# Two blocks of column products moved in TensorE's order, and two more fillers, in a six-layer local-attention stage

## The chip, the cores and the metric

The kernel runs on one Trainium2 chip, on all 8 cores at once, each with its own sequence of 128 tokens of 128 features. The time is that of the slowest core in microseconds (us) of device time; several executions are taken and the median is given. A profile is one execution, recorded instruction by instruction on the slowest core.

Each core has five engines that run their own instruction streams in order and meet through semaphores: TensorE (PE in the rows; PEld is its loading of weights), VectorE (DVE), ScalarE (ACT), GpSimd (POOL) and SyncE (SP), which here only issues DMAs. The banks of PSUM, the memory into which TensorE writes, are `ps[0]` to `ps[7]`.

## The reference, cut to what matters

The whole computes three stages with residuals around them: eight linear-attention blocks, one gated cross-attention, and six layers of local attention with a feed-forward part. The change lies in the last stage, whose layer is this:

```python
def attn_layer(x, Wqkv, qs, ksc, Wo):          # 16 heads of 64
    q, k, v = split_heads(x @ Wqkv)
    q, k = l2norm(q) * qs, l2norm(k) * ksc
    q, k = rotary(q), rotary(k)                 # q grows, k shrinks with the position
    sim = q @ k.T * 8                           # only keys at most 32 back
    return merge_heads(softmax(sim) @ v) @ Wo

def ffn_layer(x, g, bln, W1, b1, W2, b2):
    xn = (x - mean(x)) / sqrt(var(x) + 1e-5) * g + bln
    a, gate = split(xn @ W1 + b1, 2)
    return a * gelu(gate) @ W2 + b2

for i in range(6):
    x = attn_layer(shift_tokens(x), ...) + x
    x = ffn_layer(shift_tokens(x), ...) + x
```

`shift_tokens` moves the upper 64 features by one token.

## The kernel before, in words

Everything stays in SBUF for the whole run; the weights of a layer (`w3`) come by DMA two layers ahead, released by the semaphore `f3_ps` at a layer's last matmul. The values' and output's weights are multiplied together beforehand (`wvo`), so that attention's weighing lands straight in the layer's output.

A layer goes over four quads of heads (t = 0 to 3). For each quad:

- `queries_keys` and `values` project the shifted tokens `xs`. ScalarE squares the queries and keys and fetches the values (`fetch_v`, semaphore `v_sb`).
- VectorE sums the squares and multiplies by the rotary tables; GpSimd makes the inverse norms with powers (line 990) and rotates quads 0 and 1, VectorE adds and normalises the keys of quads 2 and 3 (lines 854, 860, semaphore `qkn_dve`).
- `turn_qk` transposes queries and keys on TensorE (line 416) and ScalarE copies them out (`fetch_qk`, line 621, semaphore `turn_sb`).
- `scores` (line 423) waits for the exponentials of the quad two before (`exp_sb`), which free its two PSUM banks, then runs `FILL_S[t]` fillers (`keep_clock`, line 247: matmuls of 512 columns in bf16 whose result is not read), two matmuls that write the window's mask (line 431), waits for `turn_sb` and runs eight matmul instructions for the scores (line 438).
- VectorE takes the maxima (line 869) and makes the offsets (line 872, semaphore `off_ready`), ScalarE the exponentials and their sums (`exps`, line 630), VectorE divides by the sums (`normalise_p`, lines 878 and 880, semaphore `pn_ready`).
- `turn_p` transposes these attention weights (line 416), ScalarE copies them out (`fetch_p`, line 640), and `weigh` multiplies them with the values (line 452) into `ps[0]`, on top of the residual `xa` (line 491).

After the four quads come the layer norm and the feed-forward part. The norm's bias goes through W1 separately: `w1_columns` (line 456) multiplies the 128-wide column blocks of W1 with the one bias column. Each call makes three products of one column, which are six weight loads and six matmul instructions on line 461, and counts up `cols3_ps`. Line 909 on VectorE is the only reader, behind the end of the last weighing (`av_ps`).

The order on each engine is written out by hand in that engine's `layer`. On TensorE the first three column products stand ahead of the scores of quad 2, behind a wait for all four fetches of values, since they write into the bank of the last values; the other three stand ahead of the scores of quad 3. ScalarE's order in this part is: `exps(0)`, `fetch_v(3)`, `fetch_qk(2)`, `exps(1)`, `fetch_qk(3)`, `exps(2)`, `fetch_p(0)`, `exps(3)`, `fetch_p(1)`, `fetch_p(2)`, `fetch_p(3)`. VectorE's is: `maxima(1)`, `add(3)`, `normalise_k(3)`, `maxima(2)`, `normalise_p(0)`, `maxima(3)`, `normalise_p(1)`, `normalise_p(2)`, `normalise_p(3)`.

Of the kernel before, what the change touches and what calls it, by code (L numbers as in the profile page):

```python
# [35 lines left out]

FILL_V0, FILL_V, FILL_O, FILL_LN = 2, 4, 1, 7
FILL_FOLD = 2
FILL_S = [0, 0, 1, 1]
FILL_BACK, FILL_CTX, FILL_QF, FILL_LF, FILL_DD, FILL_CT, FILL_GN = 3, 5, 1, 4, 9, 1, 5  # L40
FILL_XMS, FILL_LN3, FILL_XNF, FILL_UU, FILL_XS = 2, 2, 1, 1, 2

# [46 lines left out]
def ln_layer(n):  # L89
    return LN_LOC + 1 + n  # L90
# [20 lines left out]
def program(nc, A):  # L111
    ctx = ExitStack()
    with ctx:
# [5 lines left out]
        def sem(name):  # L119
            if name not in sems:  # L120
                sems[name] = ctx.enter_context(nc.semaphore(name))
            return sems[name]
# [114 lines left out]
        def _(pe):  # L237
# [5 lines left out]
            def keep_clock(n, bank):  # L243


                for _ in range(n):
                    pe.matmul(ps[bank][:, :].rearrange("p (h t) -> p h t", h=4), ident_h[:, :],  # L247
                              ident_h[:, :].unsqueeze(1).to_broadcast([128, 4, 128]), start=True, stop=True)
# [135 lines left out]
            def queries_keys(l, t):  # L384

                if t == 0:
                    at = W_QK + 256
                    pe.matmul(ps[KQ_BANKS[0]][:, 0:256], xs[:, :], w3[l % SLOTS][:, at:at + 256], start=True, stop=True)\
                        .then_inc(sem("k0_ps"), 1)
                    pe.matmul(ps[KQ_BANKS[1]][:, 0:256], xs[:, :], w3[l % SLOTS][:, W_QK:W_QK + 256], start=True, stop=True)\  # L390
                        .then_inc(sem("qk_ps"), 1)
                    return
                if t == 2:
                    pe.wait_ge(sem("k0_ab_ready"), l + 1)
                if t == 3:
                    pe.wait_ge(sem("ab_ready"), 2 * (QUADS * l + 2))
                pe.matmul(ps[(t + 1) % 2][:, :], xs[:, :], w3[l % SLOTS][:, W_QK + 512 * t:W_QK + 512 * t + 512],  # L397
                          start=True, stop=True).then_inc(sem("qk_ps"), 1)
# [11 lines left out]
            def turning(l, key, parts, ready, count):  # L410
                m = turn_at[key]
                if m >= 2:
                    pe.wait_ge(sem("turn_sb"), NT * l + m - 1)
                pe.wait_ge(ready, count)
                for c, part in enumerate(parts):
                    t = pe.transpose(ps[2 + m % 2][:, 128 * c:128 * c + 128], part, ident)  # L416
                t.then_inc(sem("turn_ps"), 1)

            def turn_qk(l, t):
                turning(l, ("qk", t), [a3[t][:, 2 * i:2 * i + 2, :].rearrange("p a e -> p (a e)") for i in range(4)],  # L420
                        sem("qkn_pool" if t < 2 else "qkn_dve"), 2 * l + t % 2 + 1)

            def scores(l, t):

                if t == 1:
                    pe.wait_ge(sem("v_sb"), QUADS * l + 3)
                if t >= 2:
                    pe.wait_ge(sem("exp_sb"), QUADS * l + t - 1)
                keep_clock(FILL_S[t], S_BANKS[t % 2][0])
                for b in S_BANKS[t % 2]:  # L430
                    pe.matmul(ps[b][:, 0:256].rearrange("p (j k) -> p j k", j=2), ident_h[:, :],
                              winmask_h[:, :].unsqueeze(1).to_broadcast([128, 2, 128]), start=True, stop=False,
                              skip_group_check=True)
                pe.wait_ge(sem("turn_sb"), NT * l + turn_at["qk", t] + 1)
                for j in range(2):
                    for p in range(2):
                        f = slice(64 * p, 64 * p + 64)
                        m = pe.matmul(ps[S_BANKS[t % 2][p]][:, S * j:S * j + S], qkt[t % 2][f, j, :], qkt[t % 2][f, 2 + j, :],  # L438
                                      start=False, stop=True, skip_group_check=True)
                m.then_inc(sem("s_ps"), 1)  # L440

            def turn_p(l, t):
                turning(l, ("p", t), [p3[t][:, h, :] for h in range(4)], sem("pn_ready"), QUADS * l + t + 1)
# [12 lines left out]
            def w1_columns(l, first):  # L456


                for c in range(first, first + 3):
                    at = W_G3 + (DI if c >= 3 else 0) + 128 * (c % 3)  # L460
                    pe.matmul(ps[X_BANK][:, C_COLS + c:C_COLS + c + 1], w3[l % SLOTS][:, at:at + 128], par3[:, l, Q_B:Q_B + 1],  # L461
                              start=True, stop=True, skip_group_check=True).then_inc(sem("cols3_ps"), 1)

            def layer(l):
                w = w3[l % SLOTS]
                pe.wait_ge(sem(f"w3_in{l}"), 16)
                pe.wait_ge(sem("xs_lo"), l + 1)
                pe.wait_ge(sem("xs_hi"), l + 1)
                queries_keys(l, 0)
                pe.wait_ge(sem("xa_ready"), l + 1)  # L470
                queries_keys(l, 1)
                queries_keys(l, 2)
                values(l, 0)
                values(l, 1)
                queries_keys(l, 3)
                turn_qk(l, 0)
                values(l, 2)
                scores(l, 0)
                turn_qk(l, 1)
                values(l, 3)  # L480
                scores(l, 1)
                turn_qk(l, 2)
                pe.wait_ge(sem("v_sb"), QUADS * (l + 1))
                w1_columns(l, 0)
                scores(l, 2)
                turn_qk(l, 3)
                w1_columns(l, 3)
                scores(l, 3)

                pe.wait_ge(sem("ab_ready"), 2 * QUADS * (l + 1))  # L490
                pe.matmul(ps[0][:, 0:S], ident, xa[:, :], start=True, stop=False)
                turn_p(l, 0)
                turn_p(l, 1)
                weigh(l, 0)
                turn_p(l, 2)
                weigh(l, 1)
                turn_p(l, 3)
                weigh(l, 2)
                weigh(l, 3)

                keep_clock(FILL_XMS, 4)
                pe.wait_ge(sem("xms_lo"), l + 1)
                pe.wait_ge(sem("xms_hi"), l + 1)
                pe.transpose(ps[X_BANK][:, 0:D], xms[:, :], ident).then_inc(sem("x_ps"), 1)
                keep_clock(FILL_LN3, 4)
                pe.wait_ge(sem("ln_v_ready"), ln_layer(l) + 1)
                pe.transpose(ps[5][:, 0:S], mv[:, 0:1].to_broadcast([128, 128]), ident).then_inc(sem("mean_ps"), 1)

                last = l == LAYERS - 1
                pe.wait_ge(sem("xmid_ready"), l + 1)  # L510
                if last:
                    pe.matmul(ps[0][:, 0:D], xmid[:, :], ident, start=True, stop=False)
                else:
                    pe.matmul(ps[0][:, 0:S], ident, xmid[:, :], start=True, stop=False)
                pe.wait_ge(sem("ln_rstd"), ln_layer(l) + 1)
                pe.transpose(ps[6][:, 0:S], ln_r[:, 0:1].to_broadcast([128, 128]), ident).then_inc(sem("r_ps"), 1)
                keep_clock(FILL_XNF, 4)
                if last:
                    pe.matmul(ps[0][:, 0:D], ones_row[:, :], rows[:, R_B2:R_B2 + D], start=False, stop=False)
                pe.wait_ge(sem("xnf_ready"), l + 1)  # L520
                for half, banks in ((DI, (2, 3, 4)), (0, (6, 7, 5))):
                    for (o, m), b in zip(DI_CHUNKS, banks):
                        pe.matmul(ps[b][0:m, 0:S], w[:, W_G3 + half + o:W_G3 + half + o + m], xnf[:, :],
                                  start=True, stop=True).then_inc(sem("g3_ps" if half else "a3_ps"), 1)
                keep_clock(FILL_UU, X_BANK)
                for c, (o, m) in enumerate(DI_CHUNKS):
                    pe.wait_ge(sem("uu_ready"), 3 * l + c + 1)
                    down = w[0:m, W_D3 + D * c:W_D3 + D * c + D]
                    up = uu3[0:m, c, :]
                    mm_ = pe.matmul(ps[0][:, 0:S], up if last else down, down if last else up, start=False, stop=(c == 2))  # L530
                mm_.then_inc(sem("f3_ps"), 1)
                if not last:
                    keep_clock(FILL_XS, X_BANK)

            for l in range(LAYERS):
                layer(l)
# [581 lines left out]
```

## Time and profile before

| | |
|---|---|
| median of 3 runs | 311.22 us (310.79 to 311.27) |
| the profiled execution's own time | 311.01 us |
| its span, first to last instruction, slowest core | 309.2 us |
| spans of the eight cores | 308.3 to 309.2 us |
| busy: TensorE matmul, weight loads | 264.8 us (86%), 176.2 us (57%) |
| busy: ScalarE, VectorE, GpSimd | 180.5 us (58%), 169.0 us (55%), 109.6 us (35%) |

The six layers take the last 181 us of the span. A busy share is an average: TensorE's 86% holds the fillers (57.6 us of the page's busy time) and overlapping, pipelined matmuls, whose ends are modelled. In the rows below, a time at the left is the start in us from the span's start, the next number is the duration of the group (or the time from its first start to its last end), `x6` the count, and brackets give the idle time of the engine before it and what ended it. A line 416 row is a turning; what it reads tells which: `wf` queries and keys, `dd`, `cc`, `ct` and `p` the weights of quads 0, 1, 2 and 3.

### The profile page before, as it was taken

What the parts mean: (1) busy time and instruction counts of PE and PEld (TensorE: products, weight loads), DVE (VectorE), ACT (ScalarE), POOL (GpSimd) and SP (SyncE); (2) the same over time, 40 slices, a digit from 0 to 9 for tenths busy, and PEclk for the clock granted to TensorE, in tenths of its full rate; (3) what the DMA queues carried; (4) which work ended last, traced back from release to release, by engine and by line L of the source; (5) the groups of instructions that cost most, each with busy time, mean ns of one, the idle gap of its engine ahead of it and who ended that gap; (6) DMA issues with size and microseconds to landing.
All of it is one profiled execution on the core that took longest, in us unless ns stands there. A gap on an engine that the chain in (4) does not pass through costs nothing.

```text
span 309.2 us, 4841 instructions; the slowest of 8 cores (308.3 to 309.2 us)
## 1 busy us (share of the span) xinstructions
PE 264.8 (86%) x1709; PEld 176.2 (57%) x1709; DVE 169.0 (55%) x497; ACT 180.5 (58%) x455; POOL 109.6 (35%) x181
## 2 busy tenths in 40 slices
PE   1998887989889888697999799889988998899886
PEld 1564553666657644345754675566457646764674
DVE  2324434334343335697469737863876387549743
ACT  1344533467666631269656946785588557756863
POOL 1212313223222110395029404920591079008800
PEclk9999999999999999999999999999999999999999
DMA  6999980021343000000022003100500050000000
GB/s 127 293 339 268 323 298 0 2 90 50 136 136 138 2 0 1 0 2 0 3 89 118 1 2 143 63 2 1 200 9 1 2 206 1 2 1 0 2 1 8
DMA packets 4634, 23.66 MB, mean 77 GB/s; under 512 B 897, under 2 KB 1793, under 8 KB 3073
## 3 DMA queue, kind: packets, MB, share of 16 engines
q1 hardware_dynamic: 4610, 23.36, 22.6%
q8 instruction: 13, 0.21, 0.3%
q14 instruction: 11, 0.09, 0.1%
HBM read 23.29 MB, written 0.07 MB: 76 GB/s over the span
## 4 chain that ended last, share of the span: by engine, by line
PE 44%; POOL 21%; DVE 12%; ACT 11%; issue 8%; DMA 2%; SPq 0%; POOLq 0%; DVEq 0%; ACTq 0%
PE ps L247 7%; PE ps L452 6%; POOL inv L990 6%; POOL wf L1011 5%; PE ps L416 3%; PE ps L308 3%; ACT dd L630 3%; PE ps L278 2%; PE ps L313 2%; POOL wf L1015 2%; POOL ln_r L942 2%; PE ps L461 2%; PE ps L438 2%; ACT L673 2%; POOL inv L1000 2%
## 5 line engine op out<-in xcount | busy, mean ns | idle before, releaser
L247 PE MATMUL ps<-ident_h 128*128 128x512 bf16 x198 | 57.6, 388 | 0.7 <-DVE gv L806 0.5
L942 POOL TENSOR_TENSOR ln_r<-mv,minus_half 128x1 f32<-128x1 f32 x25 | 13.7, 549 | 125.3 <-DVE mv L692 125.3
L990 POOL TENSOR_TENSOR inv<-ss,minus_half 128x4 f32<-128x4 f32 x42 | 42.1, 1021 | 1.0
L247 PEld LDWEIGHTS ps<-ident_h 128*128 128x128 bf16 x198 | 19.4, 108 | 13.4 <-issue 1.9
L452 PE MATMUL ps<-pt,w 128*128 128x128 f32 x192 | 25.1, 279 | 0.0
L407 PE MATMUL ps<-wvo,xs 128*128 128x512 f32 x48 | 23.6, 593 | 0.0
L452 PEld LDWEIGHTS ps<-pt,w 128*128 128x128 f32 x192 | 23.2, 191 | 0.2
L847 DVE TENSOR_TENSOR wf<-ps,tabs 128x512 f32<-128x512 f32 x36 | 23.0, 680 | 0.0
L869 DVE TENSOR_REDUCE mx<-ps 128x2 f32<-128x256 f32 x48 | 18.0, 418 | 7.4 <-PE ps L438 7.4
L727 DVE TENSOR_TENSOR yy<-act,ps 128x128 f32<-128x128 f32 x16 | 4.6, 288 | 30.6 <-ACT act L568 21.1
L397 PE MATMUL ps<-w,xs 128*128 128x512 f32 x36 | 19.6, 627 | 2.0 <-DVE wf L836 2.0
L565 ACT ACTIVATE hh<-ps,par 128x128 f32<-128x128 f32 x32 | 9.1, 368 | 18.9 <-PE ps L308 18.9
L621 ACT ACTIVATE qkt<-ps 128x512 f32<-128x512 f32 x24 | 14.4, 599 | 9.1 <-PE ps L416 9.1
L640 ACT ACTIVATE pt<-ps 128x512 f32<-128x512 f32 x24 | 14.4, 601 | 7.6 <-PE ps L416 7.6
L416 PE MATMUL ps<-cst,wf 128*128 128x128 f32 x96 | 15.2, 281 | 3.6 <-DVE wf L860 2.2
L438 PE MATMUL ps<-qkt 64*128 64x128 f32 x192 | 17.2, 297 | 0.0
L608 ACT ACTIVATE w<-ps 128x512 f32<-128x512 f32 x18 | 10.7, 597 | 10.7 <-PE ps L397 10.7
L613 ACT ACTIVATE w<-ps 128x512 f32<-128x512 f32 x24 | 14.3, 598 | 4.4 <-PE ps L407 4.4
L416 PEld LDWEIGHTS ps<-cst,wf 128*128 128x128 f32 x96 | 10.5, 140 | 9.6 <-issue 6.3
L241 PE MATMUL ps<-cst,xn 128*128 128x128 f32 x19 | 6.4, 335 | 11.0 <-DVE xn L697 11.0
L554 ACT ACTIVATE ekq<-ps,minus_one 128x128 f32<-128x128 f32 x16 | 5.1, 364 | 17.8 <-PE ps L289 17.8
L438 PEld LDWEIGHTS ps<-qkt 64*128 64x128 f32 x192 | 12.6, 186 | 5.0 <-issue 5.0
(200 smaller groups left out, 595.9 us busy)
## 6 DMA issues: line engine op xcount, KB each, us to landing
w<-in_w_dram SPq DMA_DIRECT2D x6, 1557.0 KB, 8.7
wf<-in_wf_dram SPq DMA_DIRECT2D x6, 1024.0 KB, 5.9
w<-in_w_dram SPq DMA_DIRECT2D x7, 768.0 KB, 14.7
w<-in_w_dram SPq DMA_DIRECT2D x1, 576.0 KB, 6.1
qks<-in_qk_scale_dram SPq DMA_DIRECT2D x1, 384.0 KB, 19.7
cst<-in_consts_dram SPq DMA_DIRECT2D x1, 320.0 KB, 7.1
w<-in_w_dram SPq DMA_DIRECT2D x1, 192.0 KB, 4.8
tok<-in_x_dram SPq DMA_DIRECT2D x1, 64.0 KB, 2.1
```

The source lines that it names most:

```text
L247: pe.matmul(ps[bank][:, :].rearrange("p (h t) -> p h t", h=4), ident_h[:, :], ident_h[:, :].unsqueeze(1).to_broadcast([128, 4, 128]), star ...
L397: pe.matmul(ps[(t + 1) % 2][:, :], xs[:, :], w3[l % SLOTS][:, W_QK + 512 * t:W_QK + 512 * t + 512], start=True, stop=True).then_inc(sem("q ...
L407: pe.matmul(ps[V_BANKS[t]][:, :], xs[:, :], wvo[:, l, 4 * t:4 * t + 4, :].rearrange("p h f -> p (h f)"), start=True, stop=True).then_inc(s ...
L416: t = pe.transpose(ps[2 + m % 2][:, 128 * c:128 * c + 128], part, ident)
L438: m = pe.matmul(ps[S_BANKS[t % 2][p]][:, S * j:S * j + S], qkt[t % 2][f, j, :], qkt[t % 2][f, 2 + j, :], start=False, stop=True, skip_grou ...
L452: m = pe.matmul(ps[0][:, 0:S], v3[:, 4 * t + i, :], pt3[t % 2][:, i, :], start=False, stop=(t == QUADS - 1 and i == 3))
L621: act.activation(qkt[t % 2][:, :, :], ps[2 + m % 2][:, :].rearrange("p (c s) -> p c s", c=4), ACT.Copy)\
L847: dve.tensor_tensor(dst[t][:, :, :].rearrange("p (c h) e -> p c h e", c=2), bank, tabs[:, l, i, :, :].unsqueeze(2).to_broadcast([128, 2, 4 ...
L869: st.mark(dve.tensor_reduce(mx3[t][:, p, :], scores, AX.X, ALU.max))
L942: pool.tensor_tensor(ln_r[:, :], mv[:, 1:2], minus_half[:, :], ALU.pow).then_inc(sem("ln_rstd"), 1)
L990: pool.tensor_tensor(inv3[t][:, h], ss3[t][:, h], minus_half[:, :].to_broadcast([128, 4]), ALU.pow)\
L1011: pool.tensor_tensor(a3[t][:, :, :].rearrange(HALVES, a=2), a3[t][:, :, :].rearrange(HALVES, a=2), b3[t][:, :, :].rearrange(HALVES, a=2)[: ...
```

## The change

On TensorE, the wait for the values and the first three column products move from ahead of the scores of quad 2 to behind the scores of quad 3, ahead of the residual's matmul. The other three move from ahead of the scores of quad 3 to between the first and the second turning of the attention weights. The fillers ahead of the scores of quads 2 and 3 become two each, in place of one. No other engine's program changes, and no product is left out.

```diff
-FILL_S = [0, 0, 1, 1]
+FILL_S = [0, 0, 2, 2]
...
                 values(l, 3)
                 scores(l, 1)
                 turn_qk(l, 2)
+                scores(l, 2)
+                turn_qk(l, 3)
+                scores(l, 3)
                 pe.wait_ge(sem("v_sb"), QUADS * (l + 1))
                 w1_columns(l, 0)
-                scores(l, 2)
-                turn_qk(l, 3)
-                w1_columns(l, 3)
-                scores(l, 3)
 
                 pe.wait_ge(sem("ab_ready"), 2 * QUADS * (l + 1))
                 pe.matmul(ps[0][:, 0:S], ident, xa[:, :], start=True, stop=False)
                 turn_p(l, 0)
+                w1_columns(l, 3)
                 turn_p(l, 1)
                 weigh(l, 0)
```

## Rows read from the trace of the kernel before

**Rows 1.** Span and mean granted clock of the slowest core.

```profile
core 2: 309.2 us, clock 0.999
```

**Rows 2.** The chain that ended last, third layer and on: start, duration, what.

```profile
203.01 0.56 PE ps L461 x6
...
208.66 0.96 PE ps L452 x8
...
230.28 0.83 PE ps L461 x6
```

**Rows 3.** Timeline of the third layer, TensorE's matmuls and weight loads.

```profile
200.49 0.83 PE L461 MATMUL ps<-par,w 128*128 128x1 f32 x6 [0.43 <-ACT w L613]
...
201.71 0.71 PE L438 MATMUL ps<-qkt 64*128 64x128 f32 x8
...
202.74 0.75 PEld L461 LDWEIGHTS ps<-par,w 128*128 128x128 f32 x6
...
203.33 0.18 PEld L247 LDWEIGHTS ps<-ident_h 128*128 128x128 bf16 x1
...
203.44 0.38 PE L247 MATMUL ps<-ident_h 128*128 128x512 bf16 x1
...
203.65 0.38 PE L431 MATMUL ps<-winmask_h,ident_h 128*128 128x256 bf16 x2
...
203.96 0.52 PEld L438 LDWEIGHTS ps<-qkt 64*128 64x128 f32 x8 [0.21 <-issue]
...
204.60 0.30 PEld L491 LDWEIGHTS ps<-xa,cst 128*128 128x128 f32 x2
...
204.82 0.47 PEld L416 LDWEIGHTS ps<-cst,dd 128*128 128x128 f32 x4
...
206.70 0.63 PE L416 MATMUL ps<-cst,cc 128*128 128x128 f32 x4 [1.17 <-DVE cc L880]
...
207.95 0.47 PEld L416 LDWEIGHTS ps<-cst,ct 128*128 128x128 f32 x4
...
208.46 0.97 PEld L452 LDWEIGHTS ps<-pt,w 128*128 128x128 f32 x8
```

**Rows 4.** Timeline of the third layer, ScalarE.

```profile
199.75 0.20 ACT L630 ACTIVATION_READ_ACCUMULATOR dd<-ps,off,inv 128x1 f32 x1
...
200.32 0.61 ACT L621 ACTIVATE qkt<-ps 128x512 f32<-128x512 f32 x1
...
202.45 0.24 ACT L630 ACTIVATION_READ_ACCUMULATOR cc<-ps,off,inv 128x1 f32 x1
...
203.05 0.60 ACT L621 ACTIVATE qkt<-ps 128x512 f32<-128x512 f32 x1 [0.36 <-PE ps L416]
...
205.57 0.60 ACT L640 ACTIVATE pt<-ps 128x512 f32<-128x512 f32 x1 [0.16 <-PE ps L416]
...
206.06 0.45 ACT L630 ACTIVATE p<-ps,off,inv 128x128 f32<-128x128 f32 x1
...
207.80 0.61 ACT L640 ACTIVATE pt<-ps 128x512 f32<-128x512 f32 x1
```

**Rows 5.** Timeline of the third layer, VectorE and GpSimd.

```profile
200.11 2.99 POOL L990 TENSOR_TENSOR inv<-ss,minus_half 128x4 f32<-128x4 f32 x3
...
201.18 0.42 DVE L860 TENSOR_TENSOR wf<-wf,inv 128x256 f32<-128x256 f32 x1 [0.33 <-POOL inv L990]
...
202.47 0.76 DVE L869 TENSOR_REDUCE mx<-ps 128x2 f32<-128x256 f32 x2 [0.87 <-PE ps L438]
...
205.87 0.69 DVE L880 TENSOR_TENSOR cc<-cc,ri 128x512 f32<-128x512 f32 x1
```

**Rows 6.** Timeline of the last layer, ScalarE and TensorE's weight loads.

```profile
297.18 0.61 ACT L640 ACTIVATE pt<-ps 128x512 f32<-128x512 f32 x1
...
297.48 0.47 PEld L416 LDWEIGHTS ps<-cst,ct 128*128 128x128 f32 x4
...
297.92 0.41 PEld L452 LDWEIGHTS ps<-pt,w 128*128 128x128 f32 x3
```

## The prediction, before the change was run

> **What bounds the kernel now.** First the spans of the cores: they lie within 0.9 us of each other, and the slowest has a granted clock of 0.999, the higher of the two levels, 2.4 GHz [rows 1], so nothing has to be put down to a disturbed core. Then the chain that ended last: through the six layers it runs mostly along the in-order queues, and in every layer it passes both blocks of column products (line 461) and then the second weighing (line 452) [rows 2]. Read that way the change takes two blocks, 0.83 + 0.56 = 1.39 us a layer, off the chain. So I went to the timeline of one layer (the third; its first block stands at 200.49 and the fourth layer's at 230.28, a period of 29.8 us, and all six show the same order) and read TensorE [rows 3], ScalarE [rows 4], and VectorE with GpSimd [rows 5] side by side, to find every place where two arrivals are close.
>
> There is such a place: the weighing of quad 1, weigh(1). TensorE loads its first weights at 208.46 [rows 3]. ScalarE's fetch_p(1), which it waits for, ends at 207.80 + 0.61 = 208.41 [rows 4], 0.05 before. TensorE itself would have been free at 208.39: the turning of quad 2 ahead of it begins to load at 207.95 [rows 3], and the same turning needs 0.44 to the next load where nothing else is awaited (297.48 to 297.92) [rows 6]. So weigh(1) is released by ScalarE, with 0.07 us between it and TensorE's own queue. The printed chain gives the place to TensorE, because matmul ends are modelled and reach 208.66 [rows 2]. A gain counts only as far as both arrivals move; a loss on either counts nearly in full.
>
> ScalarE's arrival hangs on one thing: fetch_p(0), exps(3) and fetch_p(1) run back to back, starting at 205.57, 206.06 and 207.80, and fetch_p(0) starts after 0.16 us of idle ended by TensorE's turning of quad 0 [rows 4]. TensorE's turn_p(0) is thus on the path, through ScalarE.
>
> **Scores of quad 2: earlier, but not what decides.** Before, ScalarE's fetch_v(3) releases the first column block (idle 0.43 before it), and the scores load at 201.71 [rows 3]. Without the block they need exps(0), done at 199.95, and fetch_qk(2), done at 200.32 + 0.61 = 200.93 [rows 4]. The two fillers hide there: behind exps(0) they and the masks would be through at 199.95 + 0.90 = 200.85 (the 0.90 is worked out below), before 200.93. With 0.05 for the release the scores start at 200.98, 0.73 earlier. VectorE's maxima follow 0.76 behind a start of scores (201.71 to 202.47), so at 201.74, after the normalising of the keys that ends at 201.60; the offset behind them starts at 202.60, when the second of GpSimd's three powers (200.11 + 2/3 of 2.99 = 202.10) is done [rows 5]. turn_qk(3) needs the same keys and is done long before ScalarE wants it: exps(1) ends at 202.45 + 0.24 = 202.69, so fetch_qk(3) starts near 202.6 in place of 203.05, losing its 0.36 of idle, and exps(2), which before ended 0.16 ahead of 205.57, at 205.41, ends 0.47 earlier, near 204.94 [rows 4].
>
> **Scores of quad 3: released by exps(1).** Their fillers stand behind the wait for exps(1), 202.69. From there: 0.05 to the weight load (as weigh(1) above), 0.11 to the first filler's matmul (203.33 to 203.44), 0.21 for each of two fillers (203.44 to 203.65), 0.31 from the masks to the scores (203.65 to 203.96) [rows 3]: 0.05 + 0.11 + 0.42 + 0.31 = 0.89, about 0.90. The scores start at 203.59, 0.37 earlier than 203.96. The second filler is exposed here: with one they would start at 203.38, since fetch_qk(3) is in by 203.2. No row shows a filler released by ScalarE. Lower bound 0.79 (the 0.11 hidden in the wait), upper 0.99 (0.14 for the release, as from VectorE's 206.56 to TensorE's 206.70 [rows 3, 5]). I take 0.90, from the rows of the same forms.
>
> **The first column block in its new place.** It now stands between scores(3) and xa, so ahead of turn_p(0). The wait for v_sb in front of it is long met. Its price is six weight loads: from its first load to the next block's is 202.74 to 203.33 = 0.59 [rows 3]. Lower bound 0.56, its share of the chain [rows 2]; upper bound 0.83, its busy time in the first place [rows 3], which holds the latency of its last matmul. I take 0.59, since here too other loads run right up to the block. Behind it are xa (0.64 after the scores' load, 203.96 to 204.60), turn_p(0) (0.22 later, 204.82) and the fetch (205.57) [rows 3, 4], unchanged in length: 1.61 in all. So fetch_p(0) starts at 203.59 + 0.59 + 1.61 = 205.79: **0.22 later** than 205.57, though the scores were 0.37 earlier. ScalarE has exps(2) done at 204.94 and then idles 0.85 in place of 0.16.
>
> **From there to the end of the layer.** exps(3) starts at 206.06 + 0.22 = 206.28; its offset is not late (0.37 earlier, by scores(3)). fetch_p(1) ends at 208.41 + 0.22 = 208.63, weigh(1) loads at 208.68. What is queued behind it, turn_p(3) and the last two weighings, is one TensorE queue to the layer's residual, norm and next xs, and shifts with it.
>
> **The second column block** is costed at nothing. VectorE's normalising of quad 1 moves with scores(3) from 205.87 to 205.50, so turn_p(1) could start at 206.70 - 0.37 = 206.33. turn_p(0) loads from 204.82 + 0.22 = 205.04 for 0.47, the block takes 0.59: TensorE is free at 206.10. The block lies in the former idle of 1.17 before turn_p(1) [rows 3]. Were that cover gone, nothing would follow at first: weigh(1) now has its TensorE side ready at 208.39 - 0.37 = 208.02, 0.66 before ScalarE. Line 909, the only reader of all six columns, waits behind the last weighing.
>
> **A rule weighed.** Both old placings show 0.58 to 0.59 for the block, with loads in the order of the program [rows 3]. The Trainium skill (TensorE: Matmul & The Clock Gate, Part 2) says that the queue pulls weight loads ahead of running matmuls, while matmuls stay in program order. The second half speaks against this change: independent products ahead of a turning hold it up. The first half, taken to its end, is the rival below that ends faster, at 309.0.
>
> **The sum.** Layers 0 to 4: +0.22 each, 1.10. In the last layer weigh(1) is released by TensorE at 297.92, while fetch_p(1), ended at 297.18 + 0.61 = 297.79, would have allowed 297.84 [rows 6]: 0.08 is absorbed, +0.14. Together +1.24 us. The profiled execution took 311.01, so 312.25; the median of the runs shown is 0.21 above that one: 312.46, called **312.4**. By the bounds, fetch_p(0) shifts by 0.79 - 0.90 + 0.56 - 0.37 = +0.08 to 0.99 - 0.90 + 0.83 - 0.37 = +0.55 a layer, 311.6 to 314.4.
>
> **Rivals.** About 0.2% (0.62 us, 0.10 a layer) is what a measurement of this kernel can tell from no change.
> - *Faster: the column weights load under other work.* If the six loads go ahead under the scores or the waits, the block costs next to nothing, fetch_p(0) moves by -0.37, and both arrivals at weigh(1) move together: 6 x 0.37 = 2.2 us, 309.0. It decides once the block costs under 0.37 - 0.10 = 0.27. For it: the printed chain, which counts both blocks as path. Against: 0.58 to 0.59 twice, even behind a wait of 0.43 [rows 3]. Chance 0.08.
> - *A draw: scores(3) gain more than I give them.* If one filler's 0.21 vanishes into the wait for exps(1), or the block costs under 0.47, the shift is 0 to 0.1: 311.2 to 311.8. For it: at the scores of quad 2 the fillers do vanish. Against: at quad 3 ScalarE is the later one by 0.35, and fillers follow its signal. Chance 0.20.
> - *Much slower:* the block at its upper price, 0.83: the shift is 0.46, 311.2 + 5 x 0.46 + 0.38 = 313.9. Against: its 0.83 is latency of one-column matmuls, which the next loads ran under. Chance 0.10.
> - The forecast, +0.10 to +0.4 a layer: 0.62.
>
> Faster 0.08, same 0.20, slower 0.72. The range 311.1 to 313.6 takes in the forecast's own (311.8 to 313.6) and the draw, and leaves out the faster rival and most of the dearest.
>
> **What the changed profile would show.** In the third layer: no idle of TensorE for fetch_v(3); scores(2) about 0.7 earlier; fetch_qk(3) without idle; scores(3) 0.9 behind the end of exps(1); six loads of line 461 between scores(3) and xa; ScalarE idle 0.7 to 0.9 before fetch_p(0), in place of 0.16; TensorE's idle before turn_p(1) down from 1.17 to about 0.3, and a new idle of some 0.6 before weigh(1), ended by ScalarE; a period of 30.0 us. The forecast is wrong if fetch_p(0) comes no later against the layer's start, or if weigh(1) is no longer what ScalarE releases.

## The result: 0.6% slower, and the profile after

The changed kernel takes 312.77 us in the median (312.41 to 314.25, 9 executions) against 311.22 (310.79 to 311.76, 9 executions). The ratio is 1.0061, 95% interval 1.0048 to 1.0073, or +1.90 us (1.49 to 2.27); the medians alone lie 1.55 us apart. The forecast was 312.4, slower, by +1.24 us. The measured time lies inside the forecast's range and in its direction, and the added time was forecast about a third too small. All ratios and medians below leave out executions in which a die was held at a lower clock.

First the layers. Of the chain that ended last, the starts of the second to the last layer's projections, in the kernel before,

```profile
158.33 0.68 PE ps L388 x2
...
188.13 0.68 PE ps L388 x2
...
217.93 0.68 PE ps L388 x2
...
277.50 0.68 PE ps L388 x2
```

and in the changed one:

```profile
158.93 0.68 PE ps L388 x2
...
188.94 0.68 PE ps L388 x2
...
218.95 0.68 PE ps L388 x2
...
278.97 0.68 PE ps L388 x2
```

The third layer takes 30.01 us where it took 29.80. The four layers from the second to the fifth take 120.04 against 119.17, 0.22 more each. The first layer (30.17 against 29.95) also has +0.22. From the last layer's start to the end of the span (310.8 and 309.2) it is 31.83 against 31.70: +0.13. In the layers the change costs 1.2 us, with the shares that the forecast gave.

The third layer starts 0.81 later here, so 0.81 is to be taken off each time below to compare it with before. TensorE's weight loads, answering to [rows 3]:

```profile
201.79 0.52 PEld L438 LDWEIGHTS ps<-qkt 64*128 64x128 f32 x8 [0.43 <-ACT qkt L621]
202.53 0.42 PEld L416 LDWEIGHTS ps<-cst,wf 128*128 128x128 f32 x4 [0.22 <-issue]
203.55 0.11 PEld L247 LDWEIGHTS ps<-ident_h 128*128 128x128 bf16 x2 [0.60 <-ACT cc L630]
203.78 0.31 PEld L431 LDWEIGHTS ps<-winmask_h,ident_h 128*128 128x128 bf16 x2
204.31 0.52 PEld L438 LDWEIGHTS ps<-qkt 64*128 64x128 f32 x8 [0.21 <-issue]
204.95 0.74 PEld L461 LDWEIGHTS ps<-par,w 128*128 128x128 f32 x6
205.61 0.30 PEld L490 LDWEIGHTS ps<-xa,cst 128*128 128x128 f32 x2
205.84 0.47 PEld L416 LDWEIGHTS ps<-cst,dd 128*128 128x128 f32 x4
206.28 0.75 PEld L461 LDWEIGHTS ps<-par,w 128*128 128x128 f32 x6
207.02 0.42 PEld L416 LDWEIGHTS ps<-cst,cc 128*128 128x128 f32 x4
...
209.48 0.97 PEld L452 LDWEIGHTS ps<-pt,w 128*128 128x128 f32 x8 [0.71 <-ACT pt L640]
```

And the matmuls of the two fillers of quad 3, which start together with their loads:

```profile
203.55 0.61 PE L247 MATMUL ps<-ident_h 128*128 128x512 bf16 x2 [0.36 <-ACT cc L630]
```

ScalarE, answering to [rows 4]:

```profile
203.25 0.24 ACT L630 ACTIVATION_READ_ACCUMULATOR cc<-ps,off,inv 128x1 f32 x1
203.35 0.64 ACT L621 ACTIVATE qkt<-ps 128x512 f32<-128x512 f32 x1
...
206.58 0.60 ACT L640 ACTIVATE pt<-ps 128x512 f32<-128x512 f32 x1 [0.84 <-PE ps L416]
207.08 0.45 ACT L630 ACTIVATE p<-ps,off,inv 128x128 f32<-128x128 f32 x1
...
208.82 1.10 ACT L640 ACTIVATE pt<-ps 128x512 f32<-128x512 f32 x2
```

And VectorE, answering to [rows 5]:

```profile
205.07 0.76 DVE L869 TENSOR_REDUCE mx<-ps 128x2 f32<-128x256 f32 x2 [0.68 <-PE ps L438]
...
206.21 0.69 DVE L880 TENSOR_TENSOR cc<-cc,ri 128x512 f32<-128x512 f32 x1
```

The reader is to see three things. The scores of quad 3 start 0.46 earlier (204.31 - 0.81 = 203.50, from 203.96), and VectorE with them (206.21 - 0.81 = 205.40, from 205.87): this is the gain. Then the six loads of line 461 stand between those scores and the residual, and fetch_p(0) comes at 206.58 - 0.81 = 205.77, 0.20 later than 205.57, after 0.84 us of idle ScalarE. And weigh(1), which both sides reach, now has its weight loads waiting 0.71 for ScalarE (209.48 - 0.81 = 208.67, from 208.46).

That leaves 0.7 us of the 1.9 outside the layers. The experiments look for both.

### The profile page after: what moved, and what is told of

It reads as the page before. It is cut to its first block, busy times and chain, and to the rows that moved or that the text cites. A ratio compares the mean times of both kernels' runs of the same rounds, so it can differ in the third digit from the quotient of the medians.

```text
span 310.8 us, 4865 instructions; the slowest of 8 cores (309.1 to 310.8 us)
## 1 busy us (share of the span) xinstructions
PE 271.8 (87%) x1721; PEld 178.8 (58%) x1721; DVE 169.1 (54%) x497; ACT 179.3 (58%) x455; POOL 109.7 (35%) x181
## 4 chain that ended last, share of the span: by engine, by line
PE 40%; POOL 21%; ACT 19%; DVE 9%; issue 8%; DMA 1%; SPq 0%; POOLq 0%; ACTq 0%; DVEq 0%
PE ps L247 8%; POOL inv L990 6%; POOL wf L1011 5%; PE ps L452 5%; PE ps L308 3%; ACT cc L630 3%; ACT dd L630 3%; ACT p L630 3%; PE ps L278 2%; PE ps L313 2%; POOL wf L1015 2%; POOL ln_r L942 2%; ACT L673 2%; POOL inv L1000 2%; PE ps L255 2%
## 5 line engine op out<-in xcount | busy, mean ns | idle before, releaser
L247 PE MATMUL ps<-ident_h 128*128 128x512 bf16 x210 | 62.4, 401 | 2.2 <-ACT cc L630 2.1
L1011 POOL TENSOR_TENSOR wf<-wf 128x512 f32<-128x512 f32 x12 | 15.3, 1272 | 0.4
```

Source lines behind the costliest of these rows:

```text
L1011: pool.tensor_tensor(a3[t][:, :, :].rearrange(HALVES, a=2), a3[t][:, :, :].rearrange(HALVES, a=2), b3[t][:, :, :].rearrange(HALVES, a=2)[: ...
```

## The experiments

**The theory** (called the turning theory): each layer's end is set by when TensorE releases fetch_p(0), so a column block ahead of the first turning costs its length, and the second filler of quad 3 costs its 0.21 behind exps(1). **Rivals:** the layer is set by TensorE's amount of work (two fillers more, wherever things stand); the printed chain, VectorE into the second turning, sets it; fillers hide behind waits. Each ratio is to the kernel before, timed on the same chip.

**The changed kernel again.**

> The changed kernel as it is, timed again beside the kernel before. The turning theory (each layer's fetch_p(0) on ScalarE comes 0.22 us later, because the first column block stands ahead of the first turning): layers 0 to 4 have a period of 30.01 us, as in its first profile, the last layer +0.13, so 1.2 us of the difference arise in the layers, and whatever else the total shows lies ahead of the first layer and should vary from run to run: a ratio between 1.003 and 1.006. If the change also costs something outside the layers, the ratio stays at 1.006 and the first layer starts later on the median core.

Ratio 1.0067 (1.0046 to 1.0088); periods 30.0 us, the last layer 310.3 - 278.44 = 31.86. In the layers it is as before, but the ratio is above the 1.003 to 1.006 that I had left room for (its interval still reaches into that range), and the first layer does not start later: over the eight cores its first loads stand at 127.5 to 128.3, in the kernel before at 127.4 to 128.3. So in this execution the rest is not ahead of the layers. It lies outside the span: an execution's own time less its longest span is 1.74 to 1.85 us in each of 16 executions of the kernel before (mean 1.79), and 1.79, 2.07, 2.99, 3.10 and 3.16 here. The nine first executions of the changed kernel go from 1.75 to 3.68, mean 2.30. This was in neither theory; two kernels further down are for it.

**Fillers back to one, blocks as changed**, against the changed kernel.

```diff
-FILL_S = [0, 0, 2, 2]
+FILL_S = [0, 0, 1, 1]
```

> Both column blocks as in the changed kernel, fillers back to one each. Turning theory: the second filler delays the scores of quad 3 by 0.21 behind exps(1), so without it fetch_p(0) comes 0.21 earlier than in the changed kernel, at the place of before: period 29.80 us, ratio to before 1.000. Rival, the blocks' move alone costs (0.22 a layer from the first block, the fillers hide behind the waits as they do at quad 2): period 30.01, ratio 1.004 or more. Rival, the printed chain (VectorE's normalising into the second turning sets the end): the scores come 0.6 earlier than before, period near 29.3, ratio 0.99.

Ratio 0.9999 (0.9989 to 1.0008), period 29.79, time outside the span 1.79. The whole loss in the layers is thus the second filler; the move of the blocks alone gains nothing and costs nothing. The third layer starts 0.42 earlier here than in the kernel before (187.71, from 188.13). The block and the wait can be read off its third layer:

```profile
202.86 0.52 PEld L438 LDWEIGHTS ps<-qkt 64*128 64x128 f32 x8 [0.21 <-ACT qkt L621]
203.51 0.74 PEld L461 LDWEIGHTS ps<-par,w 128*128 128x128 f32 x6
...
205.14 0.60 ACT L640 ACTIVATE pt<-ps 128x512 f32<-128x512 f32 x1 [0.62 <-PE ps L416]
```

With one filler the scores are held by fetch_qk(3), no longer by the fillers, and ScalarE still idles 0.62 before fetch_p(0) behind the block. Against the layer's start the scores come at 202.86 + 0.42 = 203.28, 0.68 earlier than before, and the period has not moved: this speaks against the printed chain, by which 0.6 less on VectorE's side would have brought the period near 29.3.

**Fillers alone, in the order of before.**

```diff
-FILL_S = [0, 0, 1, 1]
+FILL_S = [0, 0, 2, 2]
```

> The order of before, only the fillers two each. Turning theory: here both sets of fillers stand on TensorE's path, since the first block waits for fetch_v(3) and everything behind it runs without idle up to the first turning: fetch_p(0) 2 x 0.21 = 0.42 later, period 30.2 us, 2.5 us in all, ratio 1.008. Rival, fillers hide behind waits: ratio 1.000 to 1.002. Rival, TensorE's amount of work: as the changed kernel, 1.004 to 1.006.

Ratio 1.0091 (1.0078 to 1.0104), period 30.22 to 30.24: +0.43, twice 0.21. In this order nothing hides a filler; the same two cost 0.22 in the changed order, where those of quad 2 hide behind fetch_qk(2). A filler has no price of its own; its place has one. A theory by the amount of work would have given both orders the same.

**Both blocks behind the first turning, fillers two each**, against the changed kernel.

```diff
                 scores(l, 3)
-                pe.wait_ge(sem("v_sb"), QUADS * (l + 1))
-                w1_columns(l, 0)
...
                 turn_p(l, 0)
+                pe.wait_ge(sem("v_sb"), QUADS * (l + 1))
+                w1_columns(l, 0)
                 w1_columns(l, 3)
```

> Fillers two each as in the changed kernel, but both column blocks between the first and the second turning, so that nothing but the residual stands ahead of the first. Turning theory: fetch_p(0) comes 0.6 to 0.67 earlier than in the changed kernel and 0.4 earlier than before, VectorE's side is also 0.4 earlier, and both blocks fit before the second turning: period 29.35 to 29.45 us, ratio 0.992 to 0.994. Rival, TensorE's amount of work sets the layer (two fillers more, 0.42 us): the order makes no difference, period 30.0, ratio 1.004 to 1.006. In between, if the two blocks together hold up the second turning: period 29.5 to 29.8.

Ratio 0.9934 (0.9921 to 0.9947), period 29.32, just under the 29.35 to 29.45 that I expected, and 0.69 a layer less than the changed kernel with the same instructions. The block's place ahead of the first turning is worth its whole length; the amount of work, the same in both, does not set the layer. The time outside the span is 2.30 to 2.73 us in its four executions, which is why the ratio is nearer to 1 than the periods (6 x 0.47 = 2.8 us) say.

**One block at a time, fillers one each**, against the kernel before. The second block alone moved to between the turnings:

```diff
                 turn_qk(l, 3)
-                w1_columns(l, 3)
                 scores(l, 3)
...
                 turn_p(l, 0)
+                w1_columns(l, 3)
```

> Order and fillers of before, only the second column block moved to between the first and the second turning. Turning theory: scores of quad 3 are then held by fetch_qk(3), which ends at 203.65 in the third layer of before, so they start 0.26 earlier, and with them fetch_p(0) and VectorE's side: period 29.53 us in place of 29.79, 1.6 us in all, ratio 0.995. Rival, TensorE's amount of work sets the layer: period 29.79, ratio 1.000.

Period 29.52, as expected, but a ratio of 0.9971 (0.9959 to 0.9984), less gain than 0.995. The cores show where it went: the median core's span fell by 1.5 us (308.41 to 306.86, means over the executions), the slowest core's only by 1.0 (309.06 to 308.07). In the profiled execution two cores have 308.2 and 308.6 us where the others have 306.4 to 307.2. The slowest, in stretches of the last layer (busy time of PE, PEld, DVE, ACT, POOL with counts, granted clock, DMA):

```profile
292.00:293.00 1.00, 1.00 (x12) 1.00 (x11) 0.83 (x4) 1.00 (x5) 0.00 (x0) 1.00 0.00 0
293.00:294.00 1.00, 0.26 (x3) 0.20 (x3) 0.86 (x3) 1.00 (x5) 0.00 (x0) 1.00 0.02 8
294.00:295.00 1.00, 1.00 (x6) 1.00 (x7) 0.61 (x1) 1.00 (x7) 0.00 (x0) 0.54 0.00 0
295.00:296.00 1.00, 1.00 (x7) 1.00 (x7) 0.87 (x2) 0.54 (x2) 0.00 (x0) 0.50 0.00 0
296.00:297.00 1.00, 1.00 (x6) 1.00 (x6) 0.00 (x0) 0.00 (x0) 0.00 (x0) 0.50 0.00 0
297.00:298.00 1.00, 1.00 (x9) 1.00 (x8) 0.00 (x0) 0.50 (x1) 0.00 (x0) 0.75 0.00 0
298.00:299.00 1.00, 1.00 (x11) 1.00 (x11) 0.00 (x0) 0.19 (x2) 0.00 (x0) 1.00 0.00 0
```

TensorE's granted clock fell from 2.4 to 1.2 GHz behind a stretch in which the engine was idle for three quarters of a microsecond, and the weighings ran at half speed for some 3 us. The idle is the one before the second turning. That this idle is the reason is not shown. The kernel before idles longer at the same place of the same layer, and its eight cores all have a granted clock of 1.00 from 180 to 300 us. Here the row of this kernel, then that of the kernel before:

```profile
293.94 0.96 PE L416 MATMUL ps<-cst,cc 128*128 128x128 f32 x4 [0.74 <-DVE cc L880]
...
296.23 0.63 PE L416 MATMUL ps<-cst,cc 128*128 128x128 f32 x4 [1.33 <-DVE cc L880]
```

The profile shows the dip, not its cause; for the other executions only each core's mean clock is on record, not where a dip lay.

The first block alone moved to behind the scores of quad 3:

```diff
-                pe.wait_ge(sem("v_sb"), QUADS * (l + 1))
-                w1_columns(l, 0)
                 scores(l, 2)
...
                 scores(l, 3)
+                pe.wait_ge(sem("v_sb"), QUADS * (l + 1))
+                w1_columns(l, 0)
```

> Order and fillers of before, only the first column block moved behind the scores of quad 3. Turning theory: what the scores gain (0.5 to 0.67) the block takes back ahead of the first turning (0.67 as measured in the changed kernel): period 29.8 to 29.95 us, ratio 1.000 to 1.003. Rival, the wait of the first block for fetch_v(3) was a loss of its own on the path: period near 29.3, ratio 0.991.

Ratio 1.0009 (1.0000 to 1.0017), period 29.83. Taking the first block, and its wait for fetch_v(3), from ahead of the scores gains nothing once it stands ahead of the first turning.

**Both blocks behind the first turning, one filler, and none**, each against the kernel with two.

```diff
-FILL_S = [0, 0, 2, 2]
+FILL_S = [0, 0, 1, 1]
```

> Both column blocks between the first and the second turning, fillers one each as before. Turning theory: the scores of quad 3 start another 0.21 earlier than with two fillers; fetch_p(0) follows until it stands directly behind exps(2), 0.17 earlier: period 29.13 to 29.17 us in place of 29.32, ratio 0.9875 to 0.989. Rival, the second filler had been hidden: period 29.32, ratio 0.993. The time outside the span, if it goes with the number of instructions on TensorE, is back at 1.8 us (4841 instructions as before, where the changed kernel has 4865).

Ratio 0.9859 (0.9842 to 0.9877), a little better than the 0.9875 to 0.989 expected, period 29.12 (expected 29.13 to 29.17), time outside the span 1.75 to 1.78. Its third layer has the scores at fetch_qk(3) and ScalarE without idle before fetch_p(0):

```profile
202.62 0.52 PEld L438 LDWEIGHTS ps<-qkt 64*128 64x128 f32 x8 [0.21 <-ACT qkt L621]
203.48 0.47 PEld L416 LDWEIGHTS ps<-cst,dd 128*128 128x128 f32 x4
203.92 1.42 PEld L461 LDWEIGHTS ps<-par,w 128*128 128x128 f32 x12
204.23 0.60 ACT L640 ACTIVATE pt<-ps 128x512 f32<-128x512 f32 x1
```

```diff
-FILL_S = [0, 0, 2, 2]
+FILL_S = [0, 0, 0, 0]
```

> Both column blocks between the first and the second turning, no fillers ahead of any scores. Turning theory: the scores of quad 3 are now held by fetch_qk(3), and ScalarE runs without idle through fetch_p(0), so little is left to gain: period 29.10 to 29.15 us, ratio 0.987 to 0.988. Rival, the fillers keep the granted clock up: it falls in the layers and the time is no better than with one filler, or worse. Time outside the span near 1.8 us.

Ratio 0.9865 (0.9848 to 0.9881), period 29.06, 0.03 under what I gave. The two versions can't be told apart in time. Both beat the kernel before by 1.4%: 306.75 and 306.68 us in the median, against 310.78 beside them.

**What the time outside the span goes with.** The kernels with a scattered time outside the span have 4865 instructions, those with 1.8 us have 4841 or 4817, by the first lines of their pages. Two kernels cut this from the filler of quad 3. The changed kernel with other fillers left out:

```diff
-FILL_XMS, FILL_LN3, FILL_XNF, FILL_UU, FILL_XS = 2, 2, 1, 1, 2
+FILL_XMS, FILL_LN3, FILL_XNF, FILL_UU, FILL_XS = 1, 1, 1, 1, 2
```

> The changed kernel with two fillers a layer fewer at other places (one in place of two ahead of the transposed residual and one in place of two ahead of the mean), where TensorE waits in any case: 4841 instructions as before. In the layers nothing changes: period 30.01 us. Theory that the time outside the span goes with the number of instructions: it is 1.8 us in each execution, as before, and the ratio falls to 1.004. Rival, it goes with the second filler ahead of the scores of quad 3: 1.8 to 3.7 us, scattered, ratio 1.006.

Ratio 1.0037 (1.0018 to 1.0056), period 30.0, and 1.77, 1.78 and 1.82 us outside the span. And the faster order with more fillers where they hide:

```diff
-FILL_S = [0, 0, 2, 2]
+FILL_S = [0, 0, 3, 1]
```

> Both column blocks between the first and the second turning, three fillers ahead of the scores of quad 2 and one ahead of those of quad 3: 4865 instructions, as the changed kernel. Turning theory: only the fillers of quad 3 are on the path, so the period is that with one filler each, 29.12 us. Rival, each filler costs its 0.21: 29.5. Theory that the time outside the span goes with the number of instructions: it scatters from 1.8 to 3.7 us, as in the changed kernel. Rival, it goes with the second filler ahead of quad 3: 1.8 us in each execution.

Ratio 0.9885 (0.9867 to 0.9902), period 29.11 as with one filler each, and 1.76, 1.97 and 2.28 us outside the span. The pages begin so, the changed kernel's,

```profile
span 310.8 us, 4865 instructions; the slowest of 8 cores (309.1 to 310.8 us)
```

and that of the kernel with fillers left out elsewhere:

```profile
span 310.3 us, 4841 instructions; the slowest of 8 cores (309.0 to 310.3 us)
```

Both came out as the count has it and against the rival: two fillers fewer at harmless places, with the second filler of quad 3 kept, bring 1.8 us back; 24 instructions more, with one filler at quad 3, scatter it. These are three executions of each, and in every kernel here it was TensorE's program alone that changed its length. The periods do not care in either.

| kernel | instructions | period, us | outside the span, us | ratio |
|---|---|---|---|---|
| before | 4841 | 29.79 | 1.74 to 1.85 | 1 |
| changed (9 executions) | 4865 | 30.01 | 1.75 to 3.68 | 1.0061 |
| fillers one each | 4841 | 29.79 | 1.74 to 1.81 | 0.9999 |
| fillers alone | 4865 | 30.23 | 1.75 to 2.10 | 1.0091 |
| both behind, two each | 4865 | 29.32 | 2.30 to 2.73 | 0.9934 |
| second block alone | 4841 | 29.52 | 1.76 to 1.86 | 0.9971 |
| first block alone | 4841 | 29.83 | 1.74 to 1.84 | 1.0009 |
| both behind, one each | 4841 | 29.12 | 1.75 to 1.78 | 0.9859 |
| both behind, none | 4817 | 29.06 | 1.75 to 1.84 | 0.9865 |
| changed, fewer elsewhere | 4841 | 30.00 | 1.77 to 1.82 | 1.0037 |
| both behind, three and one | 4865 | 29.11 | 1.76 to 2.28 | 0.9885 |

## Why the prediction was right, and where it missed

*What bounds the layer.* Right. That weigh(1) is released by ScalarE with a margin of 0.07 us, against what the printed chain says, is what the outcome turned on: the VectorE side came 0.47 earlier and gained nothing. The kernels that moved both sides together (both blocks behind the first turning) gained at once.

*Scores of quad 2.* Right: 201.79 - 0.81 = 200.98, the forecast's number, released by fetch_qk(2), and fetch_qk(3) runs without idle from 203.35 - 0.81 = 202.54.

*Scores of quad 3.* The release by exps(1) was right, its price of 0.90 was too high: from 203.25 + 0.24 = 203.49 to 204.31 it is 0.82. The 0.11 from a filler's load to its matmul is gone, as the lower bound had it: behind this wait both start at 203.55.

*The first block.* Its price of 0.59 was too low: from its load to the residual's it is 204.95 to 205.61 = 0.66. Why it differs from place to place was not tried. The two errors, 0.08 and 0.07, cancel in fetch_p(0): +0.20 measured, +0.22 forecast. That is luck in the sum, inside the bounds given for each.

*The second block* hides, as forecast, but with less to spare: I gave 0.23 between its end at 206.10 and the second turning at 206.33. The second turning loads at 207.02 - 0.81 = 206.21, straight behind the block, and VectorE's product ends at 206.21 + 0.69 - 0.81 = 206.09, 0.12 before. In the kernel before, this turning loaded 0.11 behind the end of the same product (205.87 + 0.69 = 206.56):

```profile
206.67 0.42 PEld L416 LDWEIGHTS ps<-cst,cc 128*128 128x128 f32 x4 [1.38 <-ACT pt L640]
```

So both arrivals meet, and the cover is used up wholly: the block takes 0.74 here (206.28 to 207.02), not 0.59. Of the rule weighed in the prediction (the Trainium skill, TensorE: Matmul & The Clock Gate, Part 2), the half that weight loads are pulled ahead of running matmuls is not seen to help here. The six loads take 0.66 ahead of the residual and 0.74 ahead of the second turning, more than the 0.58 to 0.59 of the old places.

*The sum.* This is the step that missed. The layers' part was forecast at +1.24 and measured at 1.09 from the first layer's start to the last's, and 0.13 in the last: 1.22. The missing term is the time around the span. The forecast took 311.01 for the profiled execution, 1.8 us more than its span, and held that constant. It is constant for 4841 instructions and is not for 4865, where its mean over the nine executions is 2.30, +0.5. With 1.2 in the layers that is 1.7, inside the interval of the ratio (1.49 to 2.27); for the remaining 0.2 no cause is shown. In the profiled execution the first layer starts 0.38 later than before (128.76, from 128.38), and the slowest core had a short stretch at the lower clock ahead of the layers: 122 to 125 us with a mean granted clock of 0.58,

```profile
122.00:125.00 3.00, 3.00 (x14) 1.57 (x14) 1.62 (x12) 0.00 (x0) 0.34 (x1) 0.58 0.00 0
```

where its matmuls of line 373 took 1.32 us in the chain in place of 1.09, 0.23 of the 0.38. But this cannot stand for the nine executions: the slowest core has a mean clock of 0.995 or less in 4 of the 9, and of 0.994 in 10 of the 16 executions of the kernel before that were timed beside the second measurement.

*The rivals.* The draw needed a filler to vanish into the wait for exps(1), or a block under 0.47. Neither happened; a ratio of 0.9999 came only when the second filler was left out. The faster rival did not come by loads going ahead, but its number, 309.0, is what the same instructions give when the first block stands behind the first turning.

## What to carry to other kernels

Where two queues meet at one instruction, read both arrivals to the hundredth and put the margin beside them; a chain that prints one of them says nothing about the other. A block of independent work belongs behind the last instruction for which another engine is idle, not merely off the chain as it is printed: here the same instructions cost 0.22 us a layer in one order and save 0.47 in another. And when small instructions are added, take the time outside the span from several executions, not from one.

## What the runs showed that I had not expected

The time outside the span went with the program's length: 1.74 to 1.86 us in all 83 executions of kernels with 4841 or 4817 instructions that were timed beside each other, and up to 3.68 with 24 more. All four kernels with 4865 go above 1.86, each to its own height (2.10, 2.28, 2.73 and 3.68), in 3 to 14 executions, and 4817 instructions are no better than 4841, so the time is not in proportion to the count. What happens in that time no profile here shows; whether it comes before the first instruction, after the last or from cores that do not start together stays open, and so does whether it is the count itself or where the program's end falls in its memory.

The fillers, by their name there for the clock, were not needed ahead of the scores: without any the period was 29.06, and all eight cores had a granted clock of 1.00 from 180 to 300 us. With the second block alone moved, TensorE did run at 1.2 GHz for some 3 us in two of eight cores, and over its executions the slowest core lost a third of the gain. The idle ahead of that dip is shorter than the one in the kernel before, so it does not explain the dip by itself.
